# TensorE's order in attention: where a group of expert matmuls stands between the units of scores

### Which function is being tuned?

```python
qkv = (x @ W_qkv + b_qkv).reshape(B, S, 3, H, hd)            # B=4, S=2048, D=256, H=16, hd=16
attn = jnp.einsum('bqhd,bkhd->bhqk', q, k) / jnp.sqrt(hd)
attn = jax.nn.softmax(attn, axis=-1)
attn_out = jnp.einsum('bhqk,bkhd->bqhd', attn, v).reshape(B, S, D)
expert_out = jnp.einsum('bsd,edf->bsef', x, W_experts) + b_experts
moe_out = jnp.einsum('bsef,bse->bsf', expert_out, combine)   # combine: top 2 of 8 gates
return attn_out + moe_out
```

### What was edited?

Before, every four key tiles have the same order. Between two pairs of products stand three units, the experts and two units; the next gap has three units and no experts. After, the loop body covers eight key tiles. In its first half the experts stand behind two units and ahead of three; in its second half they stand behind three and ahead of two, as before. The turn-back stays in the gap without experts, once in a span: before, it stood behind the third unit of that gap, now it stands behind the first, with the other two units between it and the products.

```diff
-    for key in range(0, KEYS, 4):
+    for key in range(0, KEYS, 8):
         u = PAIRS * key
         scores(range(u, u + 2))
-        if key % KT == 4 and key >= KT:
-            turn_back(key // KT - 1)
         if key:
             products(key - 2)
             products(key - 1)
-        scores(range(u + 2, u + 5))
+        scores(range(u + 2, u + 4))
         if key:
             experts(key // 4 - 1)
-        scores(range(u + 5, u + 7))
+        scores(range(u + 4, u + 7))
         products(key)
         products(key + 1)
         scores(range(u + 7, u + 8))
+        if key and key % KT == 0:
+            turn_back(key // KT - 1)
+        scores(range(u + 8, u + 10))
+        products(key + 2)
+        products(key + 3)
+        scores(range(u + 10, u + 13))
+        experts(key // 4)
+        scores(range(u + 13, u + 15))
+        products(key + 4)
+        products(key + 5)
+        scores(range(u + 15, u + 16))
     experts(KEYS // 4 - 1)
     products(KEYS - 2)
     products(KEYS - 1)
```

### What did one profiled run look like?

One profiled execution on the slowest core, in us unless ns is written; L12 is line 12 of the kernel. 1 busy time (PEld: TensorE's weight loads), 2 busy tenths in 40 slices (PEclk: granted clock), 3 DMA queues, 4 the chain that ended last, 5 costly groups with the idle time before them and its releaser, 6 DMA issues.

```text
span 2829.1 us, 49364 instructions
## 1 busy us (share of the span) xinstructions
PE 2672.8 (94%) x17696; PEld 1302.6 (46%) x17696; DVE 1151.4 (41%) x2432; ACT 2375.2 (84%) x3212; POOL 328.2 (12%) x564
## 2 busy tenths in 40 slices
PE   6888887799999999999999999999999999999999
PEld 3577776643333334533333345333333453333333
DVE  7677778652222223622222236222222362222222
ACT  5678774279999997799999986999999769999998
POOL 0377782400000001000000000000000010000000
PEclk9999998899999999999999999999999999999999
DMA  3000003670404002804040018040400191404000
GB/s 124 4 0 0 0 0 131 230 181 1 58 1 72 1 16 73 202 8 57 1 73 1 8 57 221 13 58 1 72 1 8 40 231 20 58 1 58 1 9 23
DMA packets 78296, 149.55 MB, mean 53 GB/s; under 512 B 9816, under 2 KB 39768, under 8 KB 73368
## 3 DMA queue, kind: packets, MB, share of 16 engines
q1 hardware_dynamic: 78104, 146.96, 23.2%
HBM read 95.35 MB, written 51.45 MB: 52 GB/s over the span
## 4 chain that ended last, share of the span: by engine, by line
PE 77%; DVE 3%; ACT 1%; issue 1%; DVEq 0%
PE att_pv_ps L1065 34%; PE att_s_ps L1054 24%; PE att_x_ps L1086 14%; PE pr_q_ps L780 2%; PE att_x_ps L1074 1%; PE pr_v_ps L789 1%; DVE pr_piece L895 1%; DVE pr_peaks L897 0%; PE pr_xT_ps L761 0%; ACT att_probs L1121 0%; ACT pr_piece L823 0%; DVE xt L849 0%; PE pr_xT_ps L776 0%; ACT xt L805 0%; DVE pr_more L869 0%
## 5 line engine op out<-in xcount | busy, mean ns | idle before, releaser
L1121 ACT ACTIVATE att_probs<-att_s_ps 128x1024 f32<-128x1024 f32 x2048 | 1938.8, 1032 | 139.1 <-PE att_s_ps L1054 85.2
L1065 PE MATMUL att_pv_ps<-att_probs,values 128*17 128x512 f32 x8192 | 985.0, 598 | 0.0
L1054 PE MATMUL att_s_ps<-qst,kst 50*128 50x512 f32 x4096 | 739.5, 445 | 3.6 <-ACT att_probs L1121 2.3
L1159 DVE TENSOR_TENSOR att_biased<-att_x_ps,att_bpair 128x512 f32<-128x512 f32 x256 | 177.0, 691 | 1128.7 <-PE att_x_ps L1086 1122.4
L1054 PEld LDWEIGHTS att_s_ps<-qst,kst 50*128 50x128 f32 x4096 | 328.9, 186 | 651.0 <-ACT att_probs L1121 618.0
L1086 PE MATMUL att_x_ps<-att_wp,xt 128*128 128x512 f32 x1536 | 424.5, 411 | 0.0
L1065 PEld LDWEIGHTS att_pv_ps<-att_probs,values 128*17 128x17 f32 x8192 | 187.7, 96 | 484.1 <-issue 302.5
L1086 PEld LDWEIGHTS att_x_ps<-att_wp,xt 128*128 128x128 f32 x1536 | 268.3, 188 | 115.2 <-issue 69.9
L320 PE MATMUL sweep_pred<-state,wr 128*128 128x128 f32 x2048 | 267.9, 285 | 53.8 <-DVE state L305 34.2
L320 PEld LDWEIGHTS sweep_pred<-state,wr 128*128 128x128 f32 x2048 | 243.6, 195 | 78.7 <-DVE state L305 57.8
L352 POOL TENSOR_TENSOR sweep_free<-sweep_kept,drive 128x128 f32<-128x128 f32 x512 | 251.9, 516 | 167.6 <-ACT sweep_kept L328 165.2
(11 more groups left out here) (139 smaller groups left out, 1137.0 us busy)
## 6 DMA issues: line engine op xcount, KB each, us to landing
pieces<-pr_piece SPq DMA_DIRECT2D x64, 512.0 KB, 4.1
qst<-pieces SPq DMA_DIRECT2D x72, 256.0 KB
kst<-pieces SPq DMA_DIRECT2D x72, 256.0 KB
xy<-in_x SPq DMA_DIRECT2D x16, 512.0 KB, 7.8
proj_x<-in_x SPq DMA_DIRECT2D x16, 512.0 KB, 3.9
x<-proj_x SPq DMA_DIRECT2D x16, 512.0 KB, 2.9
acc<-x SPq DMA_DIRECT2D x16, 512.0 KB, 5.8
att_wpair<-in_wexp SPq DMA_DIRECT2D x16, 512.0 KB, 26.2
```

What stands on the lines that cost most here:

```text
L1054: ins = nc.tensor.matmul(s_ps[:, u % BANKS, h, :], kst[rows, g % 2, pair, kt * P:(kt + 1) * P], qst[rows, g % 2, pair, it * SPAN:(it + 1) ...
L1065: ins = nc.tensor.matmul(pv_ps[32 * h:32 * h + VC, :], values[:, kt, g * GH + h, :], probs[:, (2 * key + h // 2) % SLOTS_OF_PROBS, h % 2, ...
L1121: nc.scalar.activation(probs[:, u % SLOTS_OF_PROBS, :, :], s_ps[:, u % BANKS, :, :], ACT.Exp, scale=HD ** -0.5).then_inc(a["exp_done"].sem, 1)
L1159: nc.vector.tensor_tensor(biased[:], x_ps[:], bpair[:, g % 2, :], ALU.add).then_inc(a["x_taken"].sem, 1)
```

### How fast was the old version?

| what | before |
|---|---|
| time, median of 3 (lowest to highest) | 2833.18 us (2831.42 to 2834.25) |
| profiled execution: its own time, its span | 2830.99 us, 2829.1 us |
| mean granted clock of TensorE | 0.982 |
| TensorE matmul busy | 2672.8 us (94%) |
| ScalarE busy | 2375.2 us (84%) |
| of it the exponentials, L1121 | 1938.8 us, 2048 of them, 1032 ns one |
| ScalarE idle just before exponentials | 139.1 us, 85.2 of it put down to scores |
| products, L1065; scores, L1054; experts, L1086; busy | 985.0, 739.5, 424.5 us |

### Faster or slower?

New time over old: 0.9949, so faster.

The changed kernel took 2817.74 us (median of four runs, 2816.97 to 2821.58), the kernel before in the same comparison 2832.3 us (2827.08 to 2834.25). The ratio is 0.9949 with a 95% interval of 0.9937 to 0.9962, so the change took away 10.8 to 17.8 us, 14.4 in the middle. The forecast was 2823.5 us with a range of 2815 to 2831.

The account below looks back on a forecast made before the run. Attention was taken as bound by a loop shared by TensorE and ScalarE. Two eight-key-tile stretches gain 0.06 to 0.22 us a span, 4 to 14 us over 64 spans; taking 9.5 gave 2823.5 us, range 2815 to 2831.

Parts of the forecast that it names:

- one loop over both engines: Attention, four key tiles in the old order: TensorE and ScalarE share one loop of 7.97 us, 0.26 of it waiting.
- ScalarE starting 0.35 us late behind the experts: First half of the new order: ScalarE runs dry, starts the fourth unit late; the ninth unit then waits about 0.26 us.
- a rest of 0.05 us of waiting in the second half: Second half of the new order: ScalarE is ahead by 0.2 us, and the third unit still waits about 0.05.
- 15.76 us for eight key tiles: Eight key tiles without turn-back: 7.99 + 7.77 us instead of 15.95, a gain of 0.19.
- one more switch between scores and transposes: At the moved turn-back: adds about 0.2 us of TensorE while hiding the same wait as before.
- the upper end: Eight key tiles with turn-back: 16.4 us, top of the range from 16.25, against 16.27 before.
- The strongest way to a slower kernel: Turn-back splitting its three units costs 0.5 us in 60 spans: loss of about 8 us, 2841 us; chance of slower 0.05.

### Why was the prediction right, and the terms that it sized wrong?

**The main cause.** Alternating the experts' place takes away waits of TensorE for ScalarE that were hidden inside its rows of scores. In a span of 16 key tiles there were three gaps in which the third unit of scores waited 0.25 us for an exponential. With the experts' place alternating and the turn-back left where it was there are two, and the kernel took 2818.61 us, nearly all of the gain. The turn-back's new place hides one more wait and costs 0.2 us for itself, so the changed kernel has one waiting gap, its span went from 32.22 to 31.94 us, and it took 2817.74. Two runs show that it is ScalarE's pace that makes the order matter: with the exponentials shortened to three quarters of their columns, the old order took 2790.18 us and the new one 2797.2. There is nothing to wait for then, and what is left of the change is its cost, 0.18 us in a span.

**The loop.** The prediction took the time of four key tiles from one loop over both engines: third unit, experts, two units, products, one unit, three exponentials, 7.97 us. That it met the period of the kernel before (7.97 to 7.98 us) proves little, since its terms follow one another through one period and the last, 0.12 us, closes it. What bore it out is that the waits went where it said. The Trainium skill says in Perfetto Trace Analysis, Identifying the Most-Contended Engine, that the share of time in which TensorE is busy with matmuls isn't a good measure of how close one is to the limit. The trace agrees: TensorE stood at 94% of the span before and after, and within attention its row was closed in both, while 0.25 us were waiting inside of rows in three of four groups of four key tiles before and in one of four after.

**Why in turn.** In each of the two orders alone, one gap in four key tiles waits: with three units ahead of the experts it is that gap (except behind a turn-back, which hides the wait), with two ahead of them it is the gap without experts. The kernel with two units ahead of the experts everywhere took 2852.34 us against 2832.91 of the kernel before, so the place itself brings nothing. In turn, the first half still has its wait. That wait holds TensorE back while ScalarE goes on, and the second half finds its exponential done, if only just: it ended at 1639.81 us, and the third unit's load started at 1639.85. The prediction had that, with ScalarE starting 0.35 us late behind the experts (0.30 measured), a rest of 0.05 us of waiting in the second half, and 15.76 us for eight key tiles. The rest of waiting was sized too large: the third unit there started 0.47 us behind the first, as an unhindered one does, in the whole trace such a gap took 0.89 to 0.92 us in 124 of 127 cases, and eight key tiles took 15.70 us where they took 15.95.

**The turn-back.** The prediction gave the eight key tiles with a turn-back 16.25 to 16.4 us, with about 0.2 of it for one more switch between scores and transposes. It named no source for the 0.2, but the gaps of two and of three units (0.66 and 0.89 us) leave 0.2 beside the units themselves. The eight key tiles took 16.24. The switch itself is as sized: with the turn-back alone moved, in the old order of the experts, scores and turn-back took 1.69 us instead of 1.48, and the kernel 2845.48 us, 11.7 more than before (6 to 13 by its interval). It is the upper end, 0.15 us above the sum, that had no ground. Within the new order the move is nearly even: it hides one wait and pays one switch, and with the turn-back put back the kernel took 2818.61 us against 2817.74. The Trainium skill says in TensorEngine Tiling (Array Packing), Key Properties, that a change of tiling mode drains TensorE. The traces fit it, since a unit more in a gap costs 0.23 us (two units 0.66, three 0.89) and the gap itself 0.2 more whatever stands behind it; no run here tells a drain from another cost of the switch, nor shows that each of these handovers changes the mode.

**The sum.** These two terms made the gain of a span 0.06 to 0.22 us (0.21 by the prediction's own terms) where 0.28 was measured, and the forecast gain 9.5 us where 14.4 was. The time, 2817.74 us, lies in the lower part of the range of 2815 to 2831. The strongest way to a slower kernel, a turn-back whose split costs 0.5 us, didn't come: the split costs 0.2.

### What carries over to other kernels?

When two engines hand work to each other through a few buffers, add up the loop across both, with the latencies at the handovers, and read TensorE from start to start: a wait inside a row of matmuls doesn't show as idle. Two fixed orders that each wait at another place can be worth more in turn than either alone, here because the wait in one half lets the other engine catch up for the next. Such a gain hangs on the ratio of the engines' paces: here it was there with an exponential every 0.92 us and had turned into a loss with one every 0.70. If one engine's work gets cheaper, measure the order again.

### What did the runs show of the hardware?

An order could be priced by a sum: TensorE's own time for a span plus 0.25 us for each waiting gap met the spans of all five kernels with full exponentials within 0.06 us. TensorE's own time came from the two kernels with shortened ones, 31.48 us, and 31.66 where the turn-back splits its gap. An exponential over 768 columns lasted 0.81 us by itself, and three in a row 2.22, so one more costs 0.70; over 1024 columns it is 4.69 us for five, and 0.92 for one more. A quarter fewer columns took about a quarter off the time from one to the next, and a fifth off the duration of one by itself (1.02 to 0.81 us).
